# Vision tower: half of each layer norm's normalisation moves from VectorE to ScalarE

**Trace summary.** How to read it: one execution, slowest core, us unless ns; L and a number is a source line. 1 busy time by engine, 2 the same in 40 slices (tenths; PEclk the granted TensorE clock), 3 DMA queues, 4 the chain that set the end, 5 groups by cost and what they waited for, 6 DMA issues and landing times. The chain is left out here.

```text
span 7577.9 us, 210914 instructions
## 1 busy us (share of the span) xinstructions
PE 6384.9 (84%) x81726; PEld 4881.8 (64%) x81726; DVE 6667.7 (88%) x24235; ACT 3260.5 (43%) x6997; POOL 1882.3 (25%) x2655
## 2 busy tenths in 40 slices
PE   9799999999999997277777777689898898989888
PEld 9566666666666665155555555467777777777777
DVE  1788888888888886799999999699999999999998
ACT  0466666666666664155555555322222222222222
POOL 0223232222322222344444444201010110101010
PEclk9899999999999999588888888789999999999998
DMA  7222222222222221000000000100000000000000
GB/s 213 57 65 55 61 64 56 64 58 62 58 59 61 54 66 29 2 5 4 5 4 5 4 5 4 36 9 9 11 9 11 11 9 11 9 11 9 11 11 7
DMA packets 335660, 245.52 MB, mean 32 GB/s; under 512 B 36150, under 2 KB 333401, under 8 KB 334332
## 3 DMA queue, kind: packets, MB, share of 16 engines
q1 hardware_dynamic: 334716, 232.82, 11.3%
HBM read 61.50 MB, written 13.04 MB: 10 GB/s over the span
## 5 line engine op out<-in xcount | busy, mean ns | idle before, releaser
L580 DVE TENSOR_REDUCE negmax<-S 99x4 f32<-99x788 f32 x1024 | 995.7, 972 | 188.1 <-PE S L344 184.4
L467 ACT ACTIVATE probs<-ST 99x792 f32<-99x792 f32 x1024 | 850.5, 831 | 585.2 <-PE ST L354 571.2
L1393 PE MATMUL f_IN<-f_zT,f_wd 128*128 128x256 f32 x3200 | 821.1, 404 | 0.0
L1405 PE MATMUL f_AA<-f_hotp,f_hot 64*128 64x32 bf16 x38400 | 549.9, 175 | 281.2 <-DVE f_act L1667 235.3
L1405 PEld LDWEIGHTS f_AA<-f_hotp,f_hot 64*128 64x128 bf16 x38400 | 513.1, 94 | 381.3 <-issue 364.3
L1418 PEld LDWEIGHTS f_OT<-f_wu,f_act 128*128 128x128 f32 x6400 | 732.4, 192 | 6.0 <-issue 0.9
L1418 PE MATMUL f_OT<-f_wu,f_act 128*128 128x128 f32 x6400 | 733.0, 275 | 0.8 <-issue 0.8
L1393 PEld LDWEIGHTS f_IN<-f_zT,f_wd 128*128 128x128 f32 x3200 | 592.5, 197 | 145.3 <-issue 50.5
L344 PE MATMUL S<-ks,qs 96*99 96x198 bf16 x4096 | 546.7, 256 | 149.0 <-DVE negmax L580 139.0
L879 PE MATMUL a_SC<-a_kT,a_qm 128*128 128x198 f32 (+1 forms) x1716 | 500.4, 458 | 197.3 <-ACT a_kT L957 174.5
L1470 ACT ACTIVATE f_act<-f_IN 128x512 f32<-128x512 f32 x800 | 477.8, 597 | 424.1 <-PE f_IN L1393 424.1
(11 more groups left out here) (185 smaller groups left out, 12741.9 us busy)
## 6 DMA issues: line engine op xcount, KB each, us to landing
qs<-parts SPq DMA_DIRECT2D x768, 99.0 KB, 2.2
ks<-parts SPq DMA_DIRECT2D x768, 99.0 KB, 2.2
xbuf<-x_in SPq DMA_DIRECT2D x64, 588.0 KB, 4.5
f_hx<-tokens SPq DMA_DIRECT2D x50, 128.0 KB, 3.3
f_hr<-tokens SPq DMA_DIRECT2D x50, 128.0 KB, 3.2
out<-f_hr SPq DMA_DIRECT2D x50, 128.0 KB, 1.8
qs<-mrows SPq DMA_DIRECT2D x256, 9.3 KB
tokens<-h SPq DMA_DIRECT2D x64, 49.5 KB
```

The costliest lines, as they stand in the source:

```text
L467: A.activation(probs[:, p].rearrange("p h k w -> p h (k w)"), ST[:, :, 0:2 * W], ACT.Exp, scale=float(HD) ** -0.5).then_inc(st_taken, 1)
L580: V.tensor_reduce(negmax[:, j, :, 2 * p:2 * p + 2].rearrange("p q h -> p h q"), S[:, :, 0:2 * W].rearrange("p h (q k) -> p h q k", q=2)[:, ...
L1393: mm = nc.tensor.matmul(IN[k % 2][:, m * STEP:m * STEP + STEP], wd[:, 2 * k + m, :], zT[:, par, :], start=True, stop=True)
L1405: mm = nc.tensor.matmul(AA[slot][c][:, t * NP:t * NP + NP], hot[64 * c:64 * c + 64, g % 2, tt // TL, :, tt % TL], hotp[64 * c:64 * c + 64, ...
```

**Starting point.**

| what | value |
|---|---|
| time, median of 3 runs | 7587.62 us (7584.79 to 7591.33) |
| profiled execution, and its span | 7579.68 us, span 7577.9 us |
| whole span, busy: PE / DVE / ACT / POOL | 84% / 88% / 43% / 25% |
| 1000 to 1500 us (in the tower), busy: PE | 454.40 of 500 us |
| the same stretch: DVE | 429.91 us |
| the same stretch: ACT | 307.40 us |
| the same stretch: POOL | 144.22 us |
| the same stretch: granted TensorE clock | 1.00 |
| first and last start of the tower's z operations | 208.1 and 2995.4 us |
| z operations on VectorE | 1024, 328 / 336 / 1422 ns (least, median, most) |

**Task.**

```python
def layernorm(x, w, b):
    mu = jnp.mean(x, axis=-1, keepdims=True)
    var = jnp.mean(jnp.square(x - mu), axis=-1, keepdims=True)
    return (x - mu) * jax.lax.rsqrt(var + EPS) * w + b
...
for i in range(DEPTH):                                  # DEPTH = 4
    y = layernorm(h, ln1_w[i], ln1_b[i])                # norm 1
    qkv = (y @ qkv_w[i] + qkv_b[i]).reshape(B, NTOK, 3, HEADS, hd)
    ...
    attn = softmax(einsum('bhnd,bhmd->bhnm', q, k) * scale)
    h = h + (einsum('bhnm,bhmd->bhnd', attn, v) @ proj_w[i] + proj_b[i])
    y = layernorm(h, ln2_w[i], ln2_b[i])                # norm 2
    h = h + (gelu(y @ fc1_w[i] + fc1_b[i]) @ fc2_w[i] + fc2_b[i])
```

**Change tried.** In both norms the z of images 0 and 1 of a group stays on VectorE; that of images 2 and 3 is made by ScalarE as Identity(rstd * h + shift). GpSimd computes shift = -mean * rstd for these two images with two small operations behind the power, in its queue ahead of the next piece. The semaphore of z is split in two, one for each half, with the waits of TensorE and GpSimd changed to match. ScalarE's pieces stand at slot 11 (norm 2) and, ahead of ln1, at slot 15 (norm 1).

```diff
--- before.py
+++ after.py
@@ -84,10 +84,11 @@
     5: [("oT", -1, 1), ("high", 1, 3), ("max", 0, 2)],
     7: [("oraw", 0, 1)],
     8: [("max", 0, 3)],
+    11: [("norm2", -1, 1)],
     12: [("oraw", 0, 2), ("ln2", -1, 0), ("max", 1, 0)],
     13: [("ln2", -1, 1)],
     14: [("f1", -1, 0), ("f1", -1, 1), ("f1", -1, 2), ("f1", -1, 3)],
-    15: [("ln1", 2, 0)],
+    15: [("norm1", 2, 1), ("ln1", 2, 0)],
 }
 DVE_AT = {
     0: [("f2", -2, 0)],
@@ -101,9 +102,8 @@
     9: [("stats2", -1, 1), ("v", 1, 1)],
     10: [("o", 0, 1)],
     11: [("norm2", -1, 0)],
-    12: [("norm2", -1, 1)],
     14: [("stats1", 2, 1)],
-    15: [("o", 0, 2), ("norm1", 2, 0), ("f2", -1, 1), ("norm1", 2, 1)],
+    15: [("o", 0, 2), ("norm1", 2, 0), ("f2", -1, 1)],
 }
 POOL_AT = {
     5: [("add", 1, 0), ("max", 1, 0)],
@@ -180,6 +180,8 @@
         stats = sb("stats", [C, 2, G, 2, 6])
         mv = sb("mv", [C, 2, G, 2, 2])
         rstd = sb("rstd", [C, 2, G, 2])
+        nmean = sb("nmean", [C, 2, G // 2, 2])
+        shift = sb("shift", [C, 2, G // 2, 2])
         neghalf = sb("neghalf", [C, G, 2])
         z = sb("z", [C, 2, G, 2, DIM])
         yT = sb("yT", [128, 2, G, W])
@@ -224,7 +226,9 @@
         mv_done = [sem(f"mv_done{n}") for n in range(2)]
         veps_done = [sem(f"veps_done{n}") for n in range(2)]
         rstd_done = [sem(f"rstd_done{n}") for n in range(2)]
-        z_done = [sem(f"z_done{n}") for n in range(2)]
+        nmean_done = [sem(f"nmean_done{n}") for n in range(2)]
+        shift_done = [sem(f"shift_done{n}") for n in range(2)]
+        z_done = [[sem(f"z_done{n}{a}") for a in range(2)] for n in range(2)]
         bias_added = [sem(f"bias_added{n}") for n in range(2)]
         high_done, mid_done, low_done = (sem(f"{x}_done") for x in ("high", "mid", "low"))
         stacked = [sem(f"stacked{a}") for a in range(G // 2)]
@@ -313,7 +317,7 @@
             def turn_norm(ps, what, n, a):
                 norm = 0 if what == "ln1" else 1
                 for j in (2 * a, 2 * a + 1):
-                    upto(pe, z_done[norm], number(n, j) + 1)
+                    upto(pe, z_done[norm][a], 2 * n + j % 2 + 1)
                     for c in range(2):
                         mm = nc.tensor.transpose(ps[:, (j % 2) * W + c * C:(j % 2) * W + c * C + C], z[:, norm, j, c, :], ident[0:C, 0:C])
                 mm.then_inc(is_ready(what, n, a), 1)
@@ -467,13 +471,22 @@
                 A.activation(probs[:, p].rearrange("p h k w -> p h (k w)"), ST[:, :, 0:2 * W], ACT.Exp,
                              scale=float(HD) ** -0.5).then_inc(st_taken, 1)
 
-            def scale_shift(what, n, a, scale, shift):
+            def normalise(n, norm, a):
+                upto(act, rstd_done[norm], n + 1)
+                upto(act, shift_done[norm], n + 1)
+                for j in (2 * a, 2 * a + 1):
+                    for c in range(2):
+                        zz = A.activation(z[:, norm, j, c, :], h[:, img(n) + j, c, :], ACT.Identity,
+                                          scale=rstd[:, norm, j, c:c + 1], bias=shift[:, norm, j - 2, c:c + 1])
+                    zz.then_inc(z_done[norm][a], 1)
+
+            def scale_shift(what, n, a, scale, offset):
                 norm = 0 if what == "ln1" else 1
                 if what == "ln1" and a == 0 and n % NG == 0:
                     upto(act, wts_loaded[n // NG % 2], 16 * (n // NG // 2 + 1))
                 ps = ready(act, what, n, a)
                 A.activation(flat(yT[:, norm, 2 * a:2 * a + 2, :]), ps[:, 0:2 * W], ACT.Identity,
-                             scale=w(n, scale, scale + 1), bias=w(n, shift, shift + 1)).then_inc(is_taken(what, n, a), 1)
+                             scale=w(n, scale, scale + 1), bias=w(n, offset, offset + 1)).then_inc(is_taken(what, n, a), 1)
 
             def high(n, k):
                 a, t = divmod(k, 2)
@@ -510,7 +523,11 @@
                 if 0 <= n < NT:
                     exps(n, *divmod(s, 4))
                 for what, m, a in pieces:
-                    if what == "ln1":
+                    if what == "norm1":
+                        normalise(m, 0, a)
+                    elif what == "norm2":
+                        normalise(m, 1, a)
+                    elif what == "ln1":
                         scale_shift("ln1", m, a, LN1W, LN1B)
                     elif what == "ln2":
                         scale_shift("ln2", m, a, LN2W, LN2B)
@@ -547,7 +564,7 @@
                     for c in range(2):
                         zz = V.tensor_scalar(z[:, norm, j, c, :], h[:, img(n) + j, c, :], mv[:, norm, j, c, 0:1],
                                              rstd[:, norm, j, c:c + 1], ALU.subtract, ALU.mult)
-                    zz.then_inc(z_done[norm], 1)
+                    zz.then_inc(z_done[norm][a], 1)
 
             def split(n, k):
 
@@ -641,11 +658,17 @@
                 P.tensor_scalar(rstd[:, norm], mv[:, norm, :, :, 1], EPS, None, ALU.add).then_inc(veps_done[norm], 1)
                 upto(pool, veps_done[norm], n + 1)
                 P.tensor_tensor(rstd[:, norm], rstd[:, norm], neghalf[:], ALU.pow).then_inc(rstd_done[norm], 1)
+                upto(pool, z_done[norm][1], 2 * n)
+                P.tensor_scalar(nmean[:, norm], mv[:, norm, 2:4, :, 0], -1.0, None, ALU.mult).then_inc(nmean_done[norm], 1)
+                upto(pool, nmean_done[norm], n + 1)
+                upto(pool, rstd_done[norm], n + 1)
+                P.tensor_tensor(shift[:, norm], nmean[:, norm], rstd[:, norm, 2:4], ALU.mult).then_inc(shift_done[norm], 1)
 
             def add_bias(n, norm):
                 if norm == 0 and n % NG == 0:
                     upto(pool, wts_loaded[n // NG % 2], 16 * (n // NG // 2 + 1))
-                upto(pool, z_done[norm], number(n, G))
+                upto(pool, z_done[norm][0], 2 * n + 2)
+                upto(pool, z_done[norm][1], 2 * n + 2)
                 col = (PB, F2B)[norm]
                 hp = h[:, img(n):img(n) + G, :, :].rearrange("p i c d -> p (i c) d")
                 P.tensor_tensor(hp, hp, w(n, col, col + 128, C).rearrange("p (n d) -> p n d", n=1)
```

**Predicted.** The prediction took the waits between TensorE and VectorE that end last at the two norms as the bound. Its terms summed to +0.6 to +0.75 us a group, times 64 some +40 us: 7627 us, range 7575 to 7655.

**Outcome.** New time over old: 1.0119, so slower.

The changed kernel takes 7679.51 us (median of 4 runs, 7671.67 to 7684.91) beside 7589.48 us for the kernel before in the same series: ratio 1.0119, 95% interval 1.0105 to 1.0134, so 90 us slower.

The account below looks back on a forecast made before the run.

Parts of the forecast that it names:

- The delay: GpSimd, behind the power: two operations of about 0.24 us, with the handover some 0.53 us, delay the big bias addition.
- The hold: VectorE's first-half z run is held until GpSimd's addition ends; an addition 0.53 us later ends z 0.53 us later.
- Norm 1: At the first norm, TensorE already waits 0.53 us for z before the transposes; its queue follows: +0.5 us a group.
- Norm 2: At the second norm, delay reaches the score matmul; the dropped 1.10 us gives most back: +0.1 to +0.25 us a group.
- in its gaps: ScalarE, busy 61% in the tower, takes over two runs of four z operations per group in gaps.
- The rival outcome: In the tower, added GpSimd work hides, the maximum starts about 0.4 us a group earlier: about 7560 us; faster 0.13.

**Why the prediction had the direction right and the size too small.**

The main cause is the pair of small GpSimd operations that compute the shift: they start GpSimd's 2.35 us bias addition 0.59 us later in both norms, VectorE's z ends that much later, and TensorE with it. Added alone to the kernel before, with all of z still made by VectorE, they gave 7673.95 us beside 7589.11; the ScalarE part alone gave 7588.29. The whole change measured 7679.51 us. It was forecast at 7627 us, in a range of 7575 to 7655, so the time lies outside.

- **The delay, forecast at 0.53 us: right, slightly small.** The addition starts 2.23 us behind the start of the power instead of 1.64, so the two operations of 0.24 and 0.20 us cost 0.59 us with their handovers. The operations were sized at 0.48 us and took 0.44; the handovers were sized at 0.05 us, for which no row was named, and took 0.15.
- **The hold: right.** VectorE's z run ends 0.85 to 0.86 us after GpSimd's bias addition in the kernel before, with the whole change, with the small operations alone and with ScalarE's z alone, in both norms of the group read. The addition works on other images than the z run, so this is no wait for data. With the additions moved away from the norms the run takes 1.11 us instead of 2.34 and 2.78, and the kernel 7507.67 us. The Trainium skill, "SBUF — State Buffer", section "Who interferes with whom", says that VectorE and GpSimd share one pair of ports, that a VectorE operation in a two-port mode (tensor_scalar can be one) and a GpSimd operation shut each other out for a whole instruction, and that ScalarE never waits there. The trace agrees: while the addition ran, ScalarE's four z operations, which read h as well, took 1.64 us in all, as they do with the additions moved away (1.64 us): they were not held.
- **Norm 1, forecast at +0.5 us a group: right, slightly small, 0.60 measured.** TensorE's wait in front of the transposes rose from 0.53 to 1.13 us, and its whole queue followed.
- **Norm 2, forecast at +0.1 to +0.25 us: wrong, 0.60 measured.** This is the step that failed: the second z run that VectorE no longer makes was to give most of the delay back, through an earlier maximum behind it. But between the two score matmuls on either side of that maximum TensorE is filled by its own work: they start 2.07 us apart before and 2.08 after. The maximum did start sooner, 0.58 us behind the start of the first of them instead of 0.89, but TensorE could not use it sooner. VectorE merely waited longer: 0.64 us ahead of this maximum, and 1.06 us instead of 0.76 ahead of the next. The kernel with the small operations and VectorE's second run kept has the same 44.09 us a group as the whole change (44.08), and the kernel without the small operations and without that run has 42.90 beside 42.89: the dropped run is worth nothing here, late or on time. Over 64 groups this step was short by 0.35 to 0.5 us each, 22 to 32 us of the 50 us that the forecast was short.
- **The clock: left out of the sum.** In nine of 61 groups of the profiled execution the granted clock fell behind the longer wait (0.53 in a stretch of 3.60 us, close to the lower level of 1.2 GHz), and where this was read, sixteen matmuls took 3.59 us instead of 1.99. Eight such groups cost about 1.6 us each, 13 us; the ninth took 48.66 us, some 3 us of it with an earlier wait for a DMA (0.88 us) and a fall behind that. With the small operations alone, and so the same wait of 1.13 us, ten groups were long; in the kernel before and with the ScalarE part alone, where that wait is 0.53 to 0.54 us, none exceeded 45 us. So the longer wait goes with the fall, but what decides in which groups it comes is not shown.

The corrected sum is 64 times 1.19 us, or 76 us, and 13 to 17 us for the clock: 89 to 93 us, beside 94 in the tower of the profiled executions, from which these lengths are, and 90 between the medians.

ScalarE took its new operations in its gaps, as forecast: with the ScalarE part alone a group took 42.90 us beside 42.89. The rival outcome, about 7560 us with the GpSimd work hidden, did not come about because that work was not hidden in either norm.

**What to carry to other kernels.**

Before a small operation is put into a lightly loaded engine's queue, look at what stands behind it there: GpSimd was 29% busy in this stage, and yet two operations of 0.2 us delayed a 2.35 us addition that VectorE had to outwait. Work taken from VectorE pays only where TensorE's wait ends with it; here all the VectorE work removed was worth 0.0% by itself (7588.29 us beside 7589.11). With the change in place, ordering GpSimd's queue so that its long operation never met the z run took the kernel from 7679.51 to 7507.67 us, 1.05% under the kernel before. That order without the move was not run. A delay should be carried forward through the queue of the engine that does the most work in the stretch, and taken back only where that queue has idle time.

**What the runs showed of the hardware that was not expected.**

- The granted TensorE clock fell to 0.53 in the stretch after an idle time of only 1.13 us, in about one group of six to seven with that wait (the long groups lie four to seven groups apart); with waits of 0.54 us or less at this place no group showed such a length. It can fall elsewhere too: in the kernel before it was 0.65 from 1208 to 1212 us, and the two groups there took 43.46 and 43.37 us. Why it falls in one group and not in the next stays open.
- A ScalarE activation of 99x128 with a scale and a bias from memory took 482 ns, beside 335 ns for the same z on VectorE when that was not held; four in a row took 1.64 us, beside 1.10.
- Two GpSimd operations on four numbers per partition cost 0.24 and 0.20 us, nearly as much as the 0.24 us that the one on eight numbers takes.
